# Attention kernel: scores and exponents bank by bank, maxima read back on another queue

**Trace summary.** One profiled execution on the slowest core, in us unless ns is written; L12 is line 12 of the kernel. 1 busy time (PEld: TensorE's weight loads), 2 busy tenths in 40 slices (PEclk: granted clock), 3 DMA queues, 4 the chain that ended last, 5 costly groups with the idle time before them and its releaser, 6 DMA issues. The chain is left out here.

```text
span 2772.7 us, 49176 instructions
## 1 busy us (share of the span) xinstructions
PE 2162.8 (78%) x19467; PEld 1341.9 (48%) x19467; DVE 1926.9 (69%) x3209; ACT 1381.3 (50%) x2013; POOL 1369.4 (49%) x1035
## 2 busy tenths in 40 slices
PE   3888776776367789999989999999999986774703
PEld 1455455555145556666545555545555454553303
DVE  5564556887455446666648988789888885798576
ACT  1444425554155533333267666666666653431496
POOL 3342344555332100000048898988989888564001
PEclk7899977877578899999989999999999998887856
DMA  5331000000233130000012222222222221000001
GB/s 148 83 89 47 2 2 9 9 9 3 68 94 87 43 89 1 1 1 1 9 55 77 70 77 77 78 70 70 78 77 78 70 70 54 20 9 10 0 0 31
DMA packets 130563, 129.49 MB, mean 47 GB/s; under 512 B 21904, under 2 KB 126112, under 8 KB 127136
## 3 DMA queue, kind: packets, MB, share of 16 engines
q1 hardware_dynamic: 122784, 124.77, 16.0%
q10 hardware_dynamic: 7552, 1.58, 0.3%
HBM read 109.73 MB, written 16.58 MB: 46 GB/s over the span
## 5 line engine op out<-in xcount | busy, mean ns | idle before, releaser
L2249 POOL TENSOR_TENSOR mam_h<-mam_h,mam_c_all 128x1024 f32<-128x1024 f32 x256 | 658.5, 2587 | 89.9 <-DVE mam_h L2321 89.9
L2321 DVE TENSOR_TENSOR_SCAN mam_h<-mam_decay,mam_ps_b 128x1024 f32<-128x1024 f32 x256 | 574.6, 2275 | 102.4 <-PE mam_ps_b L1951 100.4
L1951 PEld LDWEIGHTS mam_ps_b<-mam_diag,mam_duT 64*128 64x128 f32 x4096 | 253.3, 192 | 219.8 <-DVE mam_h L2321 127.1
L2141 ACT ACTIVATE mam_decay<-mam_delta,mam_a_neg 128x508 f32<-128x508 f32 x512 | 331.2, 710 | 29.3 <-DVE mam_h L2321 25.0
L1951 PE MATMUL mam_ps_b<-mam_diag,mam_duT 64*128 64x128 f32 x4096 | 299.2, 289 | 56.0 <-DVE mam_h L2321 44.2
L789 DVE TENSOR_REDUCE at_top<-at_ps_s 128x8 f32<-128x1024 f32 x128 | 156.8, 1225 | 207.4 <-PE at_ps_s L512 207.2
L1970 PE MATMUL mam_ps_y<-mam_h,all_ident 64*64 64x512 f32 x2048 | 254.4, 612 | 10.9 <-POOL mam_h L2249 10.9
L1513 ACT ACTIVATE moe_silu<-moe_ps_g 128x512 f32<-128x512 f32 x144 | 85.9, 597 | 226.8 <-PE moe_ps_g L1456 203.5
L651 ACT ACTIVATE at_e<-at_ps_e 128x1024 f32<-128x1024 f32 x128 | 131.0, 1023 | 115.6 <-PE at_ps_e L512 111.2
L1468 PEld LDWEIGHTS moe_ps_d<-moe_w_down,moe_hidden 128*128 128x128 f32 x1152 | 139.8, 192 | 33.9 <-issue 33.9
L183 POOL TENSOR_TENSOR moe_after_rstd<-moe_after_var,all_minus_half 128x4 f32<-128x4 f32 x8 | 8.1, 1016 | 290.3 <-DVE moe_after_var L178 290.3
(11 more groups left out here) (359 smaller groups left out, 4526.5 us busy)
## 6 DMA issues: line engine op xcount, KB each, us to landing
mam_c_all<-mam_c_rows SPq DMA_DIRECT2D x256, 256.0 KB, 3.4
at_rows<-at_split SPq DMA_DIRECT2D x64, 192.0 KB, 2.9
at_q<-at_rows SPq DMA_DIRECT2D x32, 192.0 KB
at_k<-at_rows SPq DMA_DIRECT2D x32, 192.0 KB
at_q<-at_rows SPq DMA_DIRECT2D x32, 128.0 KB
at_k<-at_rows SPq DMA_DIRECT2D x32, 128.0 KB
all_x_all<-in_x SPq DMA_DIRECT2D x8, 256.0 KB, 4.6
at_q<-at_rows SPq DMA_DIRECT2D x32, 64.0 KB
```

The source lines that it names most:

```text
L1951: last = nc.tensor.matmul(ps_b[:, slot, odd, :, at // 2, x:x + HT], duT[r, d, s % DT, at, :], diag[r, chunk % SLOTS, at, :, :], start=True ...
L2141: last = nc.scalar.activation(decay[:, s % SLOTS, :, n, :, 1:T], src, ACT.Exp, scale=a_neg[:, d, s % DT, st:st + 1])
L2249: nc.gpsimd.tensor_tensor(flat(h[:, slot, :, :, :, :]), flat(h[:, slot, :, :, :, :]), flat(c_all[:, chunk, :, :, :, :]), ALU.mult).then_in ...
L2321: nc.vector.tensor_tensor_scan(row(h[:, s % H_SLOTS, :, :, :, :]), row(decay[:, s % SLOTS, :, :, :, :]), row(ps_b[:, s % 2, :, :, :, :]), ...
```

**Starting point.**

| what | value |
|---|---|
| median of 3 runs | 2771.48 us (2769.92 to 2774.62) |
| the profiled execution | 2774.65 us, span 2772.7 us |
| 100 to 260 us, in the first attention | PE busy 136.53, DVE 90.96, ACT 73.79 us; granted clock 0.96 |
| 780 to 960 us, in the second attention | PE busy 127.32, DVE 93.66, ACT 94.67 us; granted clock 0.82 |

**Computes.**

```python
q = q * cos + _rotate_half(q) * sin
k = k * cos + _rotate_half(k) * sin
scores = jnp.einsum('bhqd,bhkd->bhqk', q, k) / math.sqrt(hd)
causal = jnp.triu(jnp.ones((S, S), dtype=bool), k=1)
scores = jnp.where(causal[None, None], -jnp.inf, scores)
attn = jax.nn.softmax(scores, axis=-1)
attn_out = jnp.einsum('bhqk,bhkd->bhqd', attn, v)
...
x = x + attn_out
```

```python
scores = jnp.einsum('bshd,bthd->bhst', q, k) * scale
attn = jax.nn.softmax(scores, axis=-1)
ctx = jnp.einsum('bhst,bthd->bshd', attn, v).reshape(B, S, d)
X = X + ctx @ wo
```

**Patch.** Each of the two banks of ps_s and ps_e is filled, signalled and taken by itself: a bank of the scores and the other bank of the exponents are filled side by side, and maxima and exponentials go over 512 columns in place of 1024. The read-back of the maxima moves from ScalarE's list to the start of the sync queue's step, with four buffers in DRAM in place of two. k's rows are fetched in the first two steps of a group, not in the second and third, and the norm of the next group comes a step earlier.

```diff
@@ -288,7 +288,7 @@
 def attention(nc, stage, x_all, y_all, c, p, rope):
 
 
-    PAIRS, HALF, NS, SLOTS, RING = H // 2, 64, 3, 6, 3
+    PAIRS, HALF, NS, SLOTS, RING, TOPS = H // 2, 64, 3, 6, 3, 4
     with ExitStack() as stack:
         m = Mem(nc, stack, stage)
         NP = 4 if rope else 2
@@ -324,7 +324,7 @@
             straight = m.sb("straight", [128, 2, GT])
             turned = m.sb("turned", [128, 2, GT])
         rows_dram = nc.dram_tensor(f"{stage}_rows", (2, 2, NS, HD, PAIRS * GT), BF16).ap()
-        tops_dram = nc.dram_tensor(f"{stage}_tops", (2, NS, 2, PAIRS, T), BF16).ap()
+        tops_dram = nc.dram_tensor(f"{stage}_tops", (TOPS, NS, 2, PAIRS, T), BF16).ap()
         ps_s = m.ps("ps_s", [T, 2, NJ, T])
         ps_e = m.ps("ps_e", [T, 2, NJ, T])
         ps_o = m.ps("ps_o", [128, BANK])
@@ -349,7 +349,7 @@
         top_step = m.sem("top_step")
         split_ready = m.sem("split_ready")
         top_written = [m.sem(f"top_written{slot}") for slot in range(2)]
-        top_landed = [m.sem(f"top_landed{slot}") for slot in range(2)]
+        top_landed = [m.sem(f"top_landed{slot}") for slot in range(TOPS)]
         e_filled = m.sem("e_filled")
         e_ready = m.sem("e_ready")
         pv_ready = m.sem("pv_ready")
@@ -438,8 +438,20 @@
                             src = bass.AP(one.tensor, one.offset, [[0, count]] + list(one.ap))
                         sp.dma_start(rows[at * HD:(at + count) * HD, :], src).then_inc(landed[which][slot], 16)
 
+            def read_top(b):
+
+                slot, cols = slot_of(b)
+                sp.wait_ge(top_written[b % 2], 16 * (b // 2 + 1))
+                if b % G == 0 and b >= RING * G:
+                    sp.wait_ge(e_filled, 2 * 2 * (b - (RING - 1) * G))
+                for r in range(2):
+                    row = r * HALF + SLOTS * HD
+                    sp.dma_start(q64[row:row + NS, slot, :, cols], tops_dram[b % TOPS, :, r, :, :]).then_inc(top_landed[b % TOPS], 16)
+
             for s in range(FIRST, LAST + 1):
                 n, r = s // G, s % G
+                if batch(s - 2):
+                    read_top(s - 2)
                 if r == 3 and whole(n + LEAD):
                     write_split(n + LEAD, 0)
                 if r == 0 and whole(n + 1):
@@ -448,8 +460,8 @@
                     if n + 1 < RING:
                         sp.wait_ge(ones_ready, n + 2)
                     read_rows(n + 1, 0, (0, 1))
-                if r in (1, 2) and whole(n + 1):
-                    read_rows(n + 1, 1, (r - 1,))
+                if r in (0, 1) and whole(n + 1):
+                    read_rows(n + 1, 1, (r,))
 
         ALL_LOADED = 16 * p["n_loads"]
 
@@ -486,56 +498,57 @@
                     return last
                 fill(("v", n), emit)
 
-            def scores_free(b, x):
+            def scores_free(b, x, r):
                 slot, cols = slot_of(b)
-                if x == 0 and b % G == 0:
+                if x == 0 and r == 0 and b % G == 0:
                     for which in range(2):
                         pe.wait_ge(landed[which][slot], LANDED * (b // G // RING + 1))
                 if b > 0 or x > 0:
-                    pe.wait_ge(top_ready, 2 * b + x)
-
-            def exponents_free(b, x):
-                if x == 0:
-                    pe.wait_ge(top_landed[b % 2], 16 * 2 * (b // 2 + 1))
+                    pe.wait_ge(top_ready, 4 * b + 2 * x + r - 1)
+
+            def exponents_free(b, x, r):
+                if x == 0 and r == 1:
+                    pe.wait_ge(top_landed[b % TOPS], 16 * 2 * (b // TOPS + 1))
                 if b > 0 or x > 0:
-                    pe.wait_ge(e_ready, 2 * b + x)
-
-            def masks(b, x, dst, stationary, moving):
+                    pe.wait_ge(e_ready, 4 * b + 2 * x - r)
+
+            def mask(dst, r, stationary, moving):
+                nc.tensor.matmul(dst[:, r, :, :], stationary[:], repeat(moving[:], NJ), start=True, stop=False, skip_group_check=True)
+
+            def product(b, x, r, j, dst, left, right, rows):
+                slot, cols = slot_of(b)
+                at = slice(r * HALF, r * HALF + rows)
+                return nc.tensor.matmul(dst[:, r, j, :], left[at, slot, NJ * x + j, cols], right[at, slot, NJ * x + j, cols],
+                                        start=(not rope and j == 0), stop=(j == NJ - 1), skip_group_check=True)
+
+            def both(s, x):
+
+                now, then = batch(s), batch(s - LAG_E)
                 for r in range(2):
-                    nc.tensor.matmul(dst[:, r, :, :], stationary[:], repeat(moving[:], NJ), start=True, stop=False, skip_group_check=True)
-
-            def products(b, x, dst, left, right, rows, done):
-                slot, cols = slot_of(b)
-                for j in range(NJ):
-                    for r in range(2):
-                        at = slice(r * HALF, r * HALF + rows)
-                        last = nc.tensor.matmul(dst[:, r, j, :], left[at, slot, NJ * x + j, cols], right[at, slot, NJ * x + j, cols],
-                                                start=(not rope and j == 0), stop=(j == NJ - 1), skip_group_check=True)
-                        if j == NJ - 1:
-                            last.then_inc(done, 1)
-
-            def both(s, x):
-
-                now, then = batch(s), batch(s - LAG_E)
-                if now:
-                    scores_free(s, x)
-                    if rope:
-                        masks(s, x, ps_s, c.ident_b, c.causal_b)
-                if then:
-                    exponents_free(s - LAG_E, x)
-                    if rope:
-                        masks(s - LAG_E, x, ps_e, c.causal_b, c.ident_b)
-                if now:
-                    products(s, x, ps_s, q64, k64, SLOTS * HD, s_ready)
-                if then:
-                    products(s - LAG_E, x, ps_e, k64, q64, SLOTS * HD + NS, e_filled)
+                    if now:
+                        scores_free(s, x, r)
+                        if rope:
+                            mask(ps_s, r, c.ident_b, c.causal_b)
+                    if then:
+                        exponents_free(s - LAG_E, x, 1 - r)
+                        if rope:
+                            mask(ps_e, 1 - r, c.causal_b, c.ident_b)
+                    for j in range(NJ):
+                        if now:
+                            scored = product(s, x, r, j, ps_s, q64, k64, SLOTS * HD)
+                            if j == NJ - 1:
+                                scored.then_inc(s_ready, 1)
+                        if then:
+                            filled_e = product(s - LAG_E, x, 1 - r, j, ps_e, k64, q64, SLOTS * HD + NS)
+                            if j == NJ - 1:
+                                filled_e.then_inc(e_filled, 1)
 
             def values(b):
                 slot = b // G % 2
                 if b % G == 0:
                     bank, at = AT[("v", b // G)]
                     pe.wait_ge(taken[bank], at + 1)
-                pe.wait_ge(e_ready, 2 * b + 2)
+                pe.wait_ge(e_ready, 4 * b + 4)
                 if b > 0:
                     pe.wait_ge(attU_ready, b)
                 for k in range(NK):
@@ -645,11 +658,12 @@
                 nc.scalar.copy(split[:, which, 1, :], rest[:, which, :]).then_inc(second_ready[which], 1)
 
             def exponentiate(b, x):
-                act.wait_ge(e_filled, (2 * b + x + 1) * 2)
                 if x == 0 and b >= 2:
                     act.wait_ge(pv_ready, b - 1)
-                nc.scalar.activation(e[:, b % 2, 2 * x:2 * x + 2, :, :].rearrange("p k j t -> p (k j t)"), ps_e[:].rearrange("p r j t -> p (r j t)"),
-                                     ACT.Exp, scale=HD ** -0.5).then_inc(e_ready, 1)
+                for n, r in enumerate((1, 0)):
+                    act.wait_ge(e_filled, 4 * b + 2 * x + n + 1)
+                    nc.scalar.activation(e[:, b % 2, 2 * x + r, :, :].rearrange("p j t -> p (j t)"), ps_e[:, r, :, :].rearrange("p j t -> p (j t)"),
+                                         ACT.Exp, scale=HD ** -0.5).then_inc(e_ready, 1)
 
             def copy_u(b):
                 act.wait_ge(pv_ready, b + 1)
@@ -666,19 +680,9 @@
 
                 bank, at = AT[("t", b)]
                 act.wait_ge(taken[bank], at + 1)
-                if b >= 2:
-                    act.wait_ge(top_landed[b % 2], 16 * 2 * (b // 2))
-                act.dma_start(tops_dram[b % 2].rearrange("n r a t -> (n r a) t"), topT[:, b % 2, :]).then_inc(top_written[b % 2], 16)
-
-            def read_top(b):
-
-                slot, cols = slot_of(b)
-                act.wait_ge(top_written[b % 2], 16 * (b // 2 + 1))
-                if b % G == 0 and b >= RING * G:
-                    act.wait_ge(e_filled, 2 * 2 * (b - (RING - 1) * G))
-                for r in range(2):
-                    row = r * HALF + SLOTS * HD
-                    act.dma_start(q64[row:row + NS, slot, :, cols], tops_dram[b % 2, :, r, :, :]).then_inc(top_landed[b % 2], 16)
```

(20 more changed lines are left out.)

**After the run.** Change in run time: -2.2%.

The change takes the kernel from 2773.05 us to 2712.43 us (medians of four runs each), 60.6 us less: ratio 0.9779, 95% interval 0.9761 to 0.9797. The profiled execution took 2712.92 us, its span is 2710.8 us.

The account below looks back on a forecast made before the run. The prediction took TensorE and the in-order waits around it to bound both attentions. It counted on winning 55 of 87.9 us of TensorE waiting, some 40 in the second and 15 in the first, giving 2,715 us, range 2,682 to 2,752.

Parts of the forecast that it names:

- The read-back stalls ScalarE, the exponents behind it, and TensorE behind them: Second attention: ScalarE stands up to 5.5 us until the maxima's write lands; TensorE waits 36.1 us for exponents, first attention 6.5.
- Whole-tile refills of the scores cost 33 us of TensorE's waiting (23.4 and 9.6), which the split by banks wins back in part: Refilling ps_s waits for the whole 1024-column reduction: 23.4 us in the second attention, 9.6 us in the first.
- TensorE's own work is only reordered: Both attentions: the change was to reorder TensorE's work; the added cost named was half-size exponentials and reductions on other engines.
- xn a step earlier removes 12.3 us: Second attention: the transposition of xn for VectorE waits 12.3 us; the change makes xn a step earlier.
- 40 us from the second attention and 15 from the first: Expected gain by stage: some 40 us in the second attention and 15 us in the first.
- the total of 55: Both attentions: 55 us counted on as gain, out of 87.9 us of TensorE waiting.
- k's rows come no sooner in substance: Sync queue: not paced by steps before, only afterwards through the read-backs, so k's rows are fetched no sooner in substance.
- Half-size reductions and exponentials cost 0.17 us each: ScalarE and VectorE: 0.17 us more for each split pair, 0.34 us a batch on each engine, 11 us in each attention.
- ScalarE and VectorE come to about 80% in the second attention: Second attention: both engines reach about 80% if it shortens by a fifth, so some waits turn into others.
- The feared way to a slower kernel: Read-backs queue behind bulk q and k rows; some 14 groups each stop 6 us over their gain: about 2,850 us; slower 0.07.

**Why the forecast of the time was right, and which of its steps were not.**

The main cause of the 60.6 us: the read-back of the maxima left ScalarE's list (with four buffers in DRAM and k's rows fetched a step sooner), and the norm comes a step earlier. These two without the split by banks took the kernel from 2771.35 to 2710.53 us (ratio 0.9782), the same as the whole change (2712.43 us, 0.9779). The read-back alone gave 42.0 us and the norm alone 10.6 us; on top of the read-back the norm gave 19 to 22 us (2732.12 to 2710.53 us; or a gain of 60.8 in place of 42.0 us, each against the kernel before as timed beside it).

- *The read-back stalls ScalarE, the exponents behind it, and TensorE behind them*: right. In the trace before ScalarE stood 47.3 us in 13 times, up to 5.6 us at once in the second attention and 6.1 us in the first, since it may issue a read-back only when the write has landed: a write issued at 926.64 us let it go at 935.17 us. That TensorE's waits for exponents (36.1 and 6.5 us, 42.6 in sum) equal the 42.0 us that the read-back alone took off is partly luck. The first attention gained 11.0 us and the second, with the untouched stages ahead of it, 30.9 us. In the second the waits for exponents fell from 37.9 to 9.5 us, but TensorE's waits for the read-back rose from 2.3 to 20.1 us; and 11.6 us came from its own matmuls, which ran at a mean granted clock of 0.84 in place of 0.78.
- *Whole-tile refills of the scores cost 33 us of TensorE's waiting (23.4 and 9.6), which the split by banks wins back in part*: this step failed. The 23.4 and 9.6 us are idle time of the weight loads; the matmuls themselves waited less in the same two stretches, 740 to 970 and 90 to 270 us of the trace before:

```profile
PE at_ps_s L512 <- DVE at_top L789: 12.6, 11, 2.1
...
PE at_ps_s L505 <- DVE at_top L789: 7.8, 12, 1.0
```

  The split alone took off 9.1 us, and with the other two parts in place nothing that can be measured. A wait's total is not what its end is worth: in the first attention, with read-back and norm moved, the split brought the waits for the maxima from 19.3 to 3.4 us, a gain of 15.9 us, but each half step (one filling of the two banks of scores and the two of exponents, 20 matmuls) went from 1.52 to 1.73 us, which over 64 half steps is 13 us.
- *TensorE's own work is only reordered*: wrong for that reason. Going bank by bank doubles how often it goes from masks that take all 128 rows to products on 48 or 51 rows and back. The starts of the matmuls put the 0.21 us there: mask to product is 0.31 us where mask to mask is 0.22 us, and one more change there and one more back come to about 0.1 us each; no run isolates it. The Trainium skill, TensorEngine Tiling (Array Packing), Key Properties, says that a change of the tiling mode drains TensorE. The trace agrees in kind, if these changes of rows are such changes of mode. In the second attention, which has no masks, the 16 products of a half step took 0.56 us before and 0.55 us after. There the split shortened TensorE's waits for maxima and exponentials from 13.4 to 4.3 us (740 to 900 us, without and with it), but the next wait, for the read-back, grew from 19.1 to 27.2 us.
- *xn a step earlier removes 12.3 us*: right in kind, mis-sized and put in the wrong place. Only the second attention's wait was counted; in the first TensorE waited 13.3 us for xn as well, in the trace before from 50 to 310 us:

```profile
PE at_ps_r L470 <- DVE at_xn L193: 13.3, 6, 2.4
```

  The norm alone gave its 10.6 us there; in the second attention its wait moved over to the exponents, 36.1 to 50.6 us. On top of the read-back it gave 12.8 us in the first attention (the GELU network starts at 292.9 us in place of 305.7).
- *40 us from the second attention and 15 from the first*: measured 35.2 and 24.1. That the total of 55 lay so close to the 60.6 us is partly luck: the split was counted too high, and the norm and the first attention too low. That the single gains of the three parts, 42.0, 10.6 and 9.1 us, also add up to about the whole is no proof of an even sharing: without the split the whole is still there.
- *k's rows come no sooner in substance*: half right. Their earlier place makes up for the read-backs that now stand in the sync queue's list: with k's rows back in their old place the kernel takes 2730.08 us, 17.7 us more, so it is a condition of the gain. Whether it gains anything in the kernel before no run shows.
- *Half-size reductions and exponentials cost 0.17 us each*: right. Two reductions of 687 ns took 0.15 us more than one of 1225 ns, two exponentials of 596 ns 0.17 us more than one of 1023 ns. The Trainium skill, VectorE: DVE Perf Modes, in its section on the TRN2 errata, gives VectorE 120 cycles at 0.96 GHz and ScalarE 172 cycles at 1.2 GHz of fixed cost from PSUM, so an estimate of 0.13 and 0.14 us for one instruction more. The traces are a little above that.
- *ScalarE and VectorE come to about 80% in the second attention*: too high. The busy times before (94.67 and 93.66 us) with 11 us added, over a window of 180 us shortened by a fifth, make about 73%, and measured were 63% and 64% (100.44 and 102.53 of 160 us).
- *The feared way to a slower kernel*, read-backs that come later than their two steps of slack: it does occur, in the second attention alone and eight times, 27.2 us in all, but it replaces a larger wait instead of adding to it. The bulk rows ahead in the queue are not what holds it there: the sync queue may not issue the read-back before the write has landed. The sync queue's issues after the change:

```profile
776.87 0.67 SPq L449 DMA_DIRECT2D at_q<-at_tops  x2
777.64 1.85 SPq L439 DMA_DIRECT2D at_k<-at_rows  x3
785.07 3.27 SPq L449 DMA_DIRECT2D at_q<-at_tops  x4
```

ScalarE had sent the write out at 778.30 us; the queue has been through with k's rows since 779.5 us and issues the next read-back at 785.07 us, and TensorE, 4.35 us idle, goes on at 787.54 us.

How the second attention's 27.2 us could be won back is left open; no run here took that wait away without putting another in its place.

**What to carry to other kernels.**

An issue that must wait for a transfer does not belong in the list of an engine on which others wait; give it to a queue that has slack, and then look again at everything that shared that queue, since each such wait now paces it. Add waits up only along one chain: here the ends of the waits behind the read-back and for xn were worth about their length, and the end of the waits for refills nothing, since in one attention the finer hand-over cost TensorE about what the waits had cost, and in the other the next wait took their place. To name a cause, take away each part from the whole as well as adding each alone.

**What the runs showed of the hardware.**

- A write of only 12 KB can take several times as long beside bulk rows. In the trace before it landed after 1.4 us at the median and 9.2 us at most: the eight landings on record with reads of q's and k's rows issued from 6 us before to 3 us after took 5.2 to 9.2 us, and 17 of the other 24 took 1.4 or 1.5 us. After the change the write still took 1.3 to 7.6 us, 2.8 at the median. No run takes the rows away, so that they are the cause is not shown.
- Going from 128-row masks to products on part of the rows and back costs TensorE about 0.1 us each way at the full clock, as the starts of the matmuls have it: 1.73 us in place of 1.52 us for the same 20 matmuls.
- The busy time of TensorE misled about progress: in the first attention (100 to 240 us, read-back and norm moved) it was 137.16 of 140 us with the split and 129.89 of 140 us without it, for 1770 and 1768 matmuls.
